# First blocks' h by row tiles, norms shared with VectorE, and the end in column parts

### Which function is being tuned?

```python
h = relu(layernorm(x))                       # x: 4096 x 256, adj: 4096 x 4096, all float32
h = relu(concat([h, adj @ h], 1) @ W1)       # W1, W2: 512 x 256
h = relu(concat([h, adj @ h], 1) @ W2)
x = x + h
h = relu(layernorm(x))
head = (adj > 0) / max(sqrt(sum((adj > 0) ** 2, -1, keepdims=True)), 1e-12)
inc = adj + head
out = x + (inc @ h) / sum(inc, -1, keepdims=True)
```

### What was edited?

Block 0's and 1's h is turned, split and multiplied in four tiles of 128 rows, each tile in a PSUM bank of its own (`tile_turned`). For blocks 0, 1 and 2, VectorE scales the row tiles listed in `SCALED` without the relu, which the splits then apply; ScalarE norms the others. TensorE takes block 0's products with both halves of W1 before block 1's transposes, and runs 14 instead of 16 warming matmuls. The head's first two rounds are written out, with another order of counts, splits and sums. At the end, the last pair of chunks is multiplied part by part (`LAST_PARTS`): features 0 to 127, then features 128 to 255 in two halves of 256 columns, the latter into another bank, while VectorE takes what the earlier chunks gave for them ahead of time. Block 6's result is stored from SyncE's queue instead of GpSimd's. The low parts of the weights are made on VectorE as before.

```diff
-WARM = 16
+WARM = 14
 DIRECT = 2
-HALVED = 2
+BY_TILE = 2
+SCALED = {0: (1, 2, 3), 1: (1, 3), 2: (1, 3)}
+SCALED_ALL = sum(len(tiles) for tiles in SCALED.values())
+LAST_PARTS = ((0, slice(0, BW)), (1, slice(0, BW // 2)), (1, slice(BW // 2, BW)))
...
+        def tile_turned(t):
+            bank = (turned[:, 0, :], turned[:, 1, :], main[:, 1, 0, :], main[:, 1, 1, :])[t]
+            return bank[:, 0:K * P].rearrange("p (k n) -> p k n", k=K)
...
+            sp.wait_ge(xblk_ready, 2 * NB - 1)
+            sp.dma_start(out[NB - 2, :, :], xblk[:, :, :].rearrange("p k n -> p (k n)")).then_inc(last_stored, 16)
+            for n, (k, columns) in enumerate(LAST_PARTS):
+                sp.wait_ge(xblk_ready, 2 * NB + n)
+                sp.dma_start(out[NB - 1, :, k * BW + columns.start:k * BW + columns.stop], x_last[:, k, columns]
+                             ).then_inc(last_stored, 16)
+            sp.wait_ge(last_stored, 16 * (1 + len(LAST_PARTS)))
...
-                if b:
+                if 1 <= b < NB - 1:
...
             def head_norm(b):
                 act.wait_ge(rstd_ready, b // 2 + 2 if b else 1)
                 for t in range(IT):
+                    if t in SCALED.get(b, ()):
+                        continue
                     n = b % 2 * IT + t
                     nc.scalar.activation(x_all[:, b, t, :], x_all[:, b, t, :], ACT.Relu, bias=shift[:, n:n + 1],
                                          scale=rstd[:, n:n + 1]).then_inc(normed, 1)
-            def half_h(b, half):
-                if half == 0:
-                    act.wait_ge(first_turned, b + 1)
+            def tile_h(b, t):
+                if t < IT - 1:
+                    act.wait_ge(first_turned, (IT - 1) * b + t + 1)
                 else:
                     act.wait_ge(turned_done, b + 1)
-                nc.scalar.activation(half_of(head_h_of(b)[HI], half), half_turned(half), ACT.Copy
-                                     ).then_inc(first_hi if half == 0 else h_hi_ready, 1)
+                nc.scalar.activation(tile_of(head_h_of(b)[HI], t), tile_turned(t), ACT.Relu
+                                     ).then_inc(first_hi if t < IT - 1 else h_hi_ready, 1)
...
-                                     ACT.Copy).then_inc(h_hi_ready, 1)
+                                     ACT.Relu if b in SCALED else ACT.Copy).then_inc(h_hi_ready, 1)
...
             head_norm(0)
-            half_h(0, 0)
+            for t in range(IT):
+                tile_h(0, t)
+            split_w(1)
             ln_root(2, OTHER)
-            half_h(0, 1)
-            split_w(1)
-            for b in range(NB):
+            head_g(0)
+            head_norm(1)
+            split_chunk(0)
+            for t in range(IT):
+                tile_h(1, t)
+            split_chunk(1)
+            ln_root(3, TWO)
+            head_g(1)
+            head_norm(2)
+            split_w(2)
+            for b in range(2, NB):
...
+            def scale_x(b):
+                dve.wait_ge(rstd_ready, b // 2 + 2 if b else 1)
+                for t in SCALED[b]:
+                    n = b % 2 * IT + t
+                    nc.vector.tensor_scalar(x_all[:, b, t, :], x_all[:, b, t, :], rstd[:, n:n + 1], shift[:, n:n + 1],
+                                            ALU.mult, ALU.add).then_inc(scaled, 1)
+            def tile_h(b, t):
+                if t < IT - 1:
+                    dve.wait_ge(first_hi, (IT - 1) * b + t + 1)
                 else:
                     dve.wait_ge(h_hi_ready, b + 1)
-                high, low = (half_of(part, half) for part in head_h_of(b))
-                lo_of(low, half_turned(half), high).then_inc(first_lo if half == 0 else h_lo_ready, 1)
+                high, low = (tile_of(part, t) for part in head_h_of(b))
+                lo_of(low, tile_turned(t), high, relu=True).then_inc(first_lo if t < IT - 1 else h_lo_ready, 1)
             def head_h(b):
-                if b == 0:
-                    return
-                if b < HALVED:
-                    for half in range(2):
-                        half_h(b, half)
-                    return
                 dve.wait_ge(h_hi_ready, b + 1)
-                lo_of(head_part(LO, b).rearrange("p (k n) -> p k n", k=K), turned[:, :, :],
-                      head_part(HI, b).rearrange("p (k n) -> p k n", k=K)).then_inc(h_lo_ready, 1)
+                high, low = head_h_of(b)
+                lo_of(low, turned[:, :, :], high, relu=b in SCALED).then_inc(h_lo_ready, 1)
...
+            scale_x(0)
             split_w(0)
             dve.wait_ge(x_loaded[0], 16)
-            ln_stats(head_sums(1), 2, OTHER)
-            half_h(0, 0)
+            ln_sums([x_all[:, 1, 0, :]], IT)
+            for t in range(IT):
+                tile_h(0, t)
+            split_w(1)
+            ln_stats(ln_sums([x_all[:, 1, t, :] for t in range(1, IT)], IT + 1), 2, OTHER)
             ln_rstd(2, OTHER)
-            half_h(0, 1)
-            split_w(1)
-            for b in range(NB):
+            scale_x(1)
+            head_g(0)
+            dve.wait_ge(x_loaded[1], 16)
+            ln_sums([x_all[:, 2, 0, :]])
+            for t in range(IT):
+                tile_h(1, t)
+            ln_sums([x_all[:, 2, t, :] for t in range(1, IT)], 1)
+            ln_stats(head_sums(3), 3, TWO)
+            split_chunk(0)
+            dve.wait_ge(normed, normed_before(2))
+            ln_rstd(3, TWO)
+            scale_x(2)
+            split_chunk(1)
+            count_chunk(0)
+            head_g(1)
+            head_h(2)
+            count_chunk(1)
+            split_w(2)
+            for b in range(2, NB):
...
+            result = nat[:, :, :].rearrange("p t d -> p (t d)").rearrange("p (k n) -> p k n", k=K)
             dve.wait_ge(last_loaded, 2 * 16)
             dve.wait_ge(xblk_ready, 2 * NB - 1)
-            for k in range(K):
+            dve.wait_ge(chunk_done, 3 * CHUNKS - 2)
+            nc.vector.tensor_tensor(result[:, 1, :], main[:, 1, 1, :], rd_last, ALU.mult).then_inc(product, 1)
+            dve.wait_ge(product, NB)
+            nc.vector.tensor_tensor(x_last[:, 1, :], result[:, 1, :], x_last[:, 1, :], ALU.add).then_inc(kept_ready, 1)
+            for n, (k, columns) in enumerate(LAST_PARTS):
+                dve.wait_ge(group_done, n + 1)
                 if k == 0:
-                    dve.wait_ge(group_done, NB)
+                    source = main[:, 1, 0, :]
                 else:
-                    dve.wait_ge(chunk_done, 3 * CHUNKS)
-                result = nat[:, 2 * k:2 * k + 2, :].rearrange("p t d -> p (t d)")
-                nc.vector.tensor_tensor(result, main[:, 1, k, :], rd_last, ALU.mult).then_inc(product, 1)
-                dve.wait_ge(product, NB + k)
-                nc.vector.tensor_tensor(x_last[:, k, :], result, x_last[:, k, :], ALU.add).then_inc(xblk_ready, 1)
+                    source = turned[:, n - 1, columns]
+                    dve.wait_ge(kept_ready, 1)
+                nc.vector.tensor_tensor(result[:, k, columns], source, rd_last[:, columns], ALU.mult).then_inc(product, 1)
+                dve.wait_ge(product, NB + n + 1)
+                nc.vector.tensor_tensor(x_last[:, k, columns], result[:, k, columns], x_last[:, k, columns], ALU.add
+                                        ).then_inc(xblk_ready, 1)
...
-            def times_wb(dest, h, halved=0):
+            def times_wb(dest, h, by_tile=0):
                 for t in range(IT):
-                    if halved and t == 0:
-                        pe.wait_ge(first_lo, halved)
-                    if halved and t == IT // 2:
-                        pe.wait_ge(h_lo_ready, halved)
+                    if by_tile and t < IT - 1:
+                        pe.wait_ge(first_lo, (IT - 1) * (by_tile - 1) + t + 1)
+                    if by_tile and t == IT - 1:
+                        pe.wait_ge(h_lo_ready, by_tile)
                     for k in range(K):
                         ins = three(dest[:, t, :], [part[:, k, t * P:(t + 1) * P] for part in h],
                                     [m[:, k, :] for m in w_of[WB]], k == 0, k == K - 1)
@@ -1257,22 +1310,25 @@
             def head_turn(b):
                 if b:
                     pe.wait_ge(h_lo_ready, b)
+                by_dve = SCALED.get(b, ())
                 for t in range(IT):
-                    pe.wait_ge(normed, IT * b + t + 1)
+                    if t in by_dve:
+                        pe.wait_ge(scaled, scaled_before(b) + by_dve.index(t) + 1)
+                    else:
+                        pe.wait_ge(normed, normed_before(b) + t - sum(a < t for a in by_dve) + 1)
+                    place = tile_turned(t) if b < BY_TILE else tile_of(turned, t)
                     for k in range(K):
-                        place = main[:, 1, :, :] if b < HALVED and t >= IT // 2 else turned
-                        ins = nc.tensor.transpose(place[:, k, t * P:(t + 1) * P],
-                                                  x_all[:, b, t, k * P:(k + 1) * P], ident[:, :])
```

(109 more changed lines are left out.)

### What does the profiler show before the change?

How to read it: one execution, slowest core, us unless ns; L and a number is a source line. 1 busy time by engine, 2 the same in 40 slices (tenths; PEclk the granted TensorE clock), 3 DMA queues, 4 the chain that set the end, 5 groups by cost and what they waited for, 6 DMA issues and landing times.

```text
span 1171.3 us, 14935 instructions
## 1 busy us (share of the span) xinstructions
PE 1161.0 (99%) x5365; PEld 968.1 (83%) x5365; DVE 991.5 (85%) x924; ACT 629.7 (54%) x847; POOL 56.5 (5%) x106
## 2 busy tenths in 40 slices
PE   8999999999999999999999999999999999999998
PEld 7888888888888888888888888888888888888886
DVE  8988977878787787888989889787999889888986
ACT  6556655556565643354454544545676666665331
POOL 0000000000000000000000000000000000000000
PEclk9999999999999999999999999999999999999999
DMA  9688988888898869889898999999999999998640
GB/s 328 191 262 314 316 314 322 298 312 295 318 333 303 313 209 313 311 317 318 304 336 301 324 329 308 329 310 354 392 371 373 359 382 366 345 392 300 221 162 36
DMA packets 101017, 359.64 MB, mean 307 GB/s; under 512 B 11152, under 2 KB 11728, under 8 KB 100944
## 3 DMA queue, kind: packets, MB, share of 16 engines
q1 hardware_dynamic: 87744, 312.25, 74.6%
q0 software_dynamic: 12912, 46.18, 11.1%
q10 hardware_dynamic: 288, 0.26, 0.1%
HBM read 303.04 MB, written 55.61 MB: 306 GB/s over the span
## 4 chain that ended last, share of the span: by engine, by line
PE 97%; DVE 1%; DMA 1%; ACT 0%; issue 0%; SPq 0%; DVEq 0%; ACTq 0%
PE main L1241 31%; PE main L1242 30%; PE main L1243 30%; PE made L1241 1%; PE made L1243 1%; PE made L1242 1%; DMA raw<-inc_mem 1%; PE made L1327 1%; PE turned L1264 0%; DVE stats L846 0%; PE turned L1304 0%; DMA x_all<-x_rows 0%; ACT x_all L622 0%; ACT hi_last L759 0%; DVE h_head L838 0%; DVE made L1236 0%
## 5 line engine op out<-in xcount | busy, mean ns | idle before, releaser
L1243 PE MATMUL main<-lo,g_hi 128*128 128x512 f32 x1280 | 498.2, 389 | 0.0
L1241 PE MATMUL main<-hi,g_hi 128*128 128x512 f32 x1200 | 469.5, 391 | 0.0
L1242 PE MATMUL main<-hi,g_lo 128*128 128x512 f32 x1200 | 467.0, 389 | 0.0
L739 ACT ACTIVATE hi<-raw 128x1024 fp32r<-128x1024 f32 x256 | 270.4, 1059 | 276.6 <-PE main L1243 215.7
L838 DVE TENSOR_TENSOR lo<-raw,hi 128x1024 fp32r<-128x1024 f32 x256 | 313.0, 1223 | 122.7 <-PE main L1243 119.2
L1243 PEld LDWEIGHTS main<-lo,g_hi 128*128 128x128 f32 x1280 | 240.3, 188 | 50.4
L1241 PEld LDWEIGHTS main<-hi,g_hi 128*128 128x128 f32 x1200 | 225.3, 188 | 47.5 <-issue 0.6
L1242 PEld LDWEIGHTS main<-hi,g_lo 128*128 128x128 f32 x1200 | 225.4, 188 | 45.2
L916 DVE SCALAR_TENSOR_TENSOR acc<-raw,acc 128x1024 f32<-128x1024 f32 x120 | 146.2, 1218 | 0.7
L1241 PE MATMUL main<-hi_last,g_hi 128*128 128x512 f32 x336 | 131.0, 390 | 0.2 <-ACT hi_last L759 0.2
L1242 PE MATMUL main<-hi_last,g_lo 128*128 128x512 f32 x336 | 130.7, 389 | 0.0
(11 more groups left out here) (158 smaller groups left out, 1118.4 us busy)
## 6 DMA issues: line engine op xcount, KB each, us to landing
raw<-adj_t SPq DMA_DIRECT2D x280, 512.0 KB, 5.9
rows_late<-adj_rows SPq DMA_DIRECT2D x64, 512.0 KB, 8.1
inc_mem<-made SPq DMA_DIRECT2D x46, 512.0 KB, 6.5
nat<-adj_rows SPq DMA_DIRECT2D x32, 512.0 KB, 5.6
xblk<-adj_rows SPq DMA_DIRECT2D x32, 512.0 KB, 5.8
h_old<-h_mem POOLq DMA_DIRECT2D x28, 512.0 KB, 7.2
raw_first<-inc_mem SPq DMA_DIRECT2D x22, 512.0 KB, 6.7
raw_first<-adj_t SPq DMA_DIRECT2D x22, 512.0 KB, 6.1
```

The costliest lines, as they stand in the source:

```text
L739: nc.scalar.activation(hi_at(n), raw_at(n), ACT.Copy).then_inc(hi_ready, 1)
L1241: nc.tensor.matmul(dest, stationary[HI], moving[HI], start=start, stop=False)
L1242: nc.tensor.matmul(dest, stationary[LO], moving[HI], start=False, stop=False)
L1243: return nc.tensor.matmul(dest, stationary[HI], moving[LO], start=False, stop=stop)
```

### What were the times without the change?

| | |
|---|---|
| median of three | 1175.41 us |
| profiled execution | 1173.12 us |
| its span | 1171.3 us |
| TensorE matmuls busy | 1161.0 us, 99% |
| VectorE busy | 991.5 us, 85% |
| ScalarE busy | 629.7 us, 54% |
| mean granted TensorE clock | 0.998 |

### Did it help?

The edit hardly moved the run time (-0.26%).

The changed kernel takes 1171.22 us (median of 8, 1171.07 to 1171.85), the kernel before beside it 1174.84 us (median of 8, 1172.88 to 1176.16): ratio 0.9974, interval 0.9963 to 0.9984. The profiled executions took 1171.20 and 1173.12 us, with spans of 1169.4 and 1171.3 us: 1.9 us apart. So the trace of before accounts for only half of the gain, and the rest lies in how before's executions differ from each other, by 3.3 us against 0.8 us after.

What follows compares the result with a forecast made beforehand. The prediction took TensorE, busy for 99% of the span, as the bound. Gains of 0.3 + 0.65 + 0.3 = 1.25 us, with a little more for the head, gave 1175.4 - 1.6 = 1173.8 us, range 1172.2 to 1175.4.

Steps and rivals of the forecast that it cites:

- a store half as large: At the kernel's end: the last store, half as large, perhaps saves 0.3 us.
- The finish in parts: Behind the last matmul: 256 columns instead of 512, two operations of some 0.37 us, so 0.65 us less.
- The head: Start of the kernel, up to block 3: about 0.3 us of the gain there is left.
- 1.4 us ahead: Up to block 2's transposes: shorter TensorE waits and two warming matmuls fewer gain some 1.4 us.
- 2 us behind: Up to block 2's h and the second chunk's count: scalings and smaller pieces of h put VectorE about 2 us behind.
- a spare of 2.0 us at block 3: At block 3: its low part is done at 38.9 us and TensorE wants it at 40.9, 2.0 us spare.
- TensorE's need for it: At block 3: TensorE wants its low part after 24 matmuls, 0.228 us apart, from 35.43, at 40.9.
- A scaling: In the head on VectorE: 0.2 to 0.3 us each, 1.4 to 2.1 us together.
- the further 0.35 us: In the sum: a little for a head that keeps more, taking 1.25 us to the 1.6 us subtracted.
- the path to the slower side: VectorE some 5 us behind, TensorE waiting about 3 us more at block 3: about 1177.9 us; slower by over 0.2% 0.07.

### Why was the prediction wrong?

**The main cause, left out of it: who ends the kernel.** The forecast followed TensorE and VectorE to the last result, added a store half as large, and took the move of block 6's store from GpSimd's queue to SyncE's for nothing. In the kernel before, GpSimd's wait for that store set the end. In the three traces with it the span ended 11.2 us after the store's issue, whatever the last block's finish did: the store landed 2.9 us after its issue, and then GpSimd ran a closing instruction, DRAIN, of 7.9 us, from 1163.2 to 1171.1 in the kernel before, whose span ended at 1171.3. SyncE, which waits for the last block's stores, had come to its closing instruction at 1169.6, 1.7 us before the end; in the changed kernel it comes there 0.2 us before the end. With the whole change but this store on GpSimd the kernel took 1173.56 us; with only the wait for it moved to SyncE and the queue kept, 1171.32 us; with the whole change 1171.22 us. So next to the new finish GpSimd's wait is worth 2.2 to 2.3 us. Next to the old finish it is worth 1.5 us by the trace (4.0 us from VectorE's end to the span's end, 2.5 us with only this store moved to SyncE); the median fell by 1.2 us there, which its interval, 0.9986 to 1.0003, does not hold apart from no change. With the wait moved, GpSimd's DRAIN ran straight from the issue, at 1160.6, to 1169.1, and ended 0.2 us before SyncE's last instruction.

The Trainium skill, "DMA: Bandwidth & Descriptors", section "Issuing engines are not separate DMA queues", says that transfers issued by different engines run on the same 16 DMA engines, so that another issuer saves only issue time. The runs agree: 1171.32 us with the store on GpSimd's queue, 1171.22 us with it on SyncE's.

**The finish in parts: the size was nearly right, the place was not.** 0.65 us was forecast behind the last matmul, and the trace shows 0.72 (1.91 to 1.19 us from the last matmul's start to VectorE's end). For the last store, half as large, 0.3 us was forecast, and the stretch behind VectorE's end fell from 2.5 us with the moved store alone to 2.2 us with the parts as well. But while GpSimd set the end this saved next to nothing: with the new head and GpSimd's store the kernel took 1173.80 us without the parts and 1173.56 us with them. On top of the moved store they count: both with the old head, 1172.72 us with the moved store alone and 1171.24 us with the parts as well, a difference that holds some of the uneven clock below too. The sum added up the finish's terms, 0.65 and 0.3 us, as if they reached the end of the kernel; until the store's wait was moved, they were hidden behind it.

**The head: forecast 0.3 us gained, and the traces show 0.8 us lost.** The forecast let TensorE run 1.4 us ahead and VectorE fall 2 us behind, against a spare of 2.0 us at block 3. That VectorE would fall 2 us behind by block 3's h was right (37.68 to 39.69). The step that failed is TensorE's need for it. The 24 matmuls ahead of block 3's product were counted from 35.43, which is a line in the chain's list of longest pieces and not the first of those matmuls; the first is at 34.73, and block 3's product started at 40.29, not 40.9. The spare was 1.4 us and not 2.0. Nor was TensorE 1.4 us ahead: block 2's transposes waited 1.18 us for their norm, and after the same work the first chunk began at 24.60 instead of 25.62, 1.0 us ahead. And the forecast watched only h, while the longer wait, 0.94 us, came before it, for the low part of chunk 3. A scaling took 0.35 us, above the 0.2 to 0.3 us assumed.

**What no term held: the kernel before runs unevenly.** TensorE waits 2.05 us for block 1's h in the old head. In two of three traces with that head and wait the granted clock fell from 1.00 to 0.50 (from 2.4 to 1.2 GHz) soon after it, for 3.4 us, and in the one whose product with block 1's h started at the same time (19.01 against 19.05) block 2's transposes came 1.45 us later; in the forecast's only trace, of an execution of 1173.12 us where the median is 1174.84, it did not fall. The new head spends that time on block 0's other product, waits 0.58 us there, and kept 1.00 in each of its traces. Filling 1.8 us of the old head's wait with redundant matmuls kept the clock at 1.000 in all 8 executions, where the same kernel without them (old head, new end) had less in six of 11; the medians were 1170.89 and 1171.24 us, a difference too small to be told from that between the two sets of runs. So the new head pays some 0.8 us in each execution to be rid of some 1.45 us in many, and in the median the two cancel: 1173.80 us for the new head alone against 1173.91 us before, 1171.24 us for the new end alone against 1171.22 us for the whole. That the slower executions of the kernel before itself had this drop is inferred, as its one trace is without it, but its times speak for it. In one set of 17 executions eight took 1172.9 to 1173.6 us and nine 1174.65 to 1175.15 us, with none between and their means 1.5 us apart; the mean granted clock was 0.997 or 0.998 in all nine and 0.999 in seven of the eight. (It is below 1 in these too, as it also counts the idle end of the span.)

The Trainium skill, "TensorE: Matmul & The Clock Gate", Part 1, says that the gate follows TensorE's recent activity and is run-variable, the same kernel meeting it at another phase each time. The case agrees: after the same wait the clock stood at 1.00 in one trace and fell to 0.50 in two, and executions of one and the same kernel before had mean clocks of 0.999 and of 0.997.

**The sum.** The forecast's terms add up to 1.25 us; the further 0.35 us, to 1.6, were added without a row behind them, and the path to the slower side comes to 1177.4 us (3 us less 1), not 1177.9. By the traces: 2.5 us less from the last matmul's start to the end of the span (5.9 us before, 3.4 us after), of which 1.5 us are GpSimd's wait and 1.0 us the finish and its smaller store; 0.6 us later at that matmul; 1.9 us in all. The other 1.7 us of the measured 3.6 us lie in the distance of the profiled execution of before from the median of its runs, and part of that distance stays open: the medians of before were 1173.91, 1174.65 and 1174.84 us in three sets of runs, and its slowest execution, 1176.16 us, is more above its fastest, 1172.88 us, than one drop of 1.45 us explains.

### What carries over to other kernels?

Ask of the last microseconds which engine's last wait ends the span, and measure the distance from each engine's last instruction to the end, not only from the last result: a store that lands long before the end can still set it, and then no faster finish helps. Start a store on any queue, but let the engine that ends last anyway wait for it, and look at the closing instructions of the engine that issued it: here GpSimd's took some 8 us even without the wait. And before a wait of TensorE of some 2 us near the start is priced at its own length, look at several executions, for the clock may fall behind it in some of them.

### What did the runs show of the hardware?

- GpSimd's closing DRAIN took 7.9 us behind its wait for a store in three traces, where the span ended 11.2 us after that store's issue. With the wait moved to SyncE it took 8.5 us from the issue on, and the span ended 9.0 us after it. With the store on SyncE's queue it began some 53 us before the end and took 11.7 to 12.6 us, which cost nothing. SyncE's DRAIN took 7 ns in every trace.
- One wait of 2.05 to 2.07 us was followed by a granted clock of 1.00 in one trace and of 0.50 for 3.4 us in two; a wait of 0.25 us at the same place by 1.00. A wait of 2.04 us just behind the warming matmuls, in the trace of the new head alone, was followed by 1.00 too.
- A product in halves of 256 columns cost TensorE next to nothing: 24 such matmuls started 0.12 us apart, where 12 of 512 columns start 0.23 us apart.
